# Five boundaries between the stages of a graph network: banks, halves, batches of three, early sums and warm transposes

**Profile.** One profiled execution on the slowest core, in us unless ns is written; L12 is line 12 of the kernel. 1 busy time (PEld: TensorE's weight loads), 2 busy tenths in 40 slices (PEclk: granted clock), 3 DMA queues, 4 the chain that ended last, 5 costly groups with the idle time before them and its releaser, 6 DMA issues.

```text
span 253.1 us, 4742 instructions; the slowest of 8 cores (252.1 to 253.1 us)
## 1 busy us (share of the span) xinstructions
PE 225.1 (89%) x1718; PEld 172.3 (68%) x1718; DVE 188.6 (75%) x483; ACT 162.1 (64%) x287; POOL 24.8 (10%) x58
## 2 busy tenths in 40 slices
PE   6889989989799878789985899989999999679991
PEld 6533423344454767689974799967888888469990
DVE  2799588999999784999984999820785424399955
ACT  2268599678886755499953698653412323559992
POOL 2500600000000032000130000310000000000051
PEclk9999799999999997999999999999999999999999
DMA  5896245000044000000000000000000000000002
GB/s 116 272 331 219 84 166 168 2 3 3 9 159 146 21 3 0 0 3 0 3 3 1 0 3 0 4 0 0 0 3 0 0 4 0 0 0 4 0 3 83
DMA packets 4759, 11.46 MB, mean 45 GB/s; under 512 B 384, under 2 KB 2432, under 8 KB 4608
## 3 DMA queue, kind: packets, MB, share of 16 engines
q1 hardware_dynamic: 4736, 11.16, 13.9%
HBM read 10.63 MB, written 0.52 MB: 44 GB/s over the span
## 4 chain that ended last, share of the span: by engine, by line
PE 52%; DVE 20%; ACT 13%; issue 12%; DMA 1%; POOL 1%; DVEq 0%; ACTq 0%; POOLq 0%; SPq 0%
PE psum L522 11%; PE psum L816 7%; PE psum L1134 5%; PE psum L499 5%; DVE gat_y L286 4%; PE psum L1162 3%; PE psum L1157 3%; DVE clip_high L697 3%; PE psum L246 3%; ACT att_wt L1219 3%; DVE att_wt L1331 2%; PE psum L619 2%; PE psum L257 1%; DMA x<-in_x 1%; ACT fc_o1T L627 1%
## 5 line engine op out<-in xcount | busy, mean ns | idle before, releaser
L1331 DVE SCALAR_TENSOR_TENSOR att_wt<-att_wt,clip_high 128x1024 f32<-128x1024 f32 x32 | 37.7, 1219 | 5.5 <-ACT att_wt L1219 5.5
L1219 ACT ACTIVATE att_wt<-psum,bounds 128x1024 f32<-128x1024 f32 x32 | 33.9, 1114 | 6.7 <-PE psum L1134 6.6
L522 PE MATMUL psum<-gat_H,gat_prT 128*128 128x128 f32 x256 | 31.4, 276 | 0.0
L522 PEld LDWEIGHTS psum<-gat_H,gat_prT 128*128 128x128 f32 x256 | 29.8, 192 | 0.1
L816 PE MATMUL psum<-fc_H,clip_high 128*128 128x257 f32 x128 | 28.8, 380 | 0.0
L499 PE MATMUL psum<-ident,gat_pr 128*128 128x128 f32 x192 | 25.2, 274 | 2.8 <-ACT gat_pr L432 2.8
L816 PEld LDWEIGHTS psum<-fc_H,clip_high 128*128 128x128 f32 x128 | 24.1, 190 | 3.3
L499 PEld LDWEIGHTS psum<-ident,gat_pr 128*128 128x128 f32 x192 | 21.5, 141 | 4.3 <-ACT gat_pr L432 4.3
L432 ACT ACTIVATE gat_pr<-gat_t,gat_shift 128x1024 f32<-128x1024 f32 x16 | 18.4, 1149 | 9.3 <-DVE gat_shift L306 8.0
L439 ACT ACTIVATE gat_prT<-psum 128x1024 f32<-128x1024 f32 x24 | 24.2, 1008 | 0.1
L286 DVE CUSTOM_DVE_ANT_0 gat_y<-gat_s2row,nbias 128x1024 f32<-128x1024 f32 x16 | 19.3, 1209 | 6.5 <-ACT gat_s2row L267 6.5
(11 more groups left out here) (171 smaller groups left out, 397.2 us busy)
## 6 DMA issues: line engine op xcount, KB each, us to landing
adj<-in_adjT SPq DMA_DIRECT2D x8, 512.0 KB, 8.1
adj<-in_adj SPq DMA_DIRECT2D x8, 512.0 KB, 3.3
later<-in_later SPq DMA_DIRECT2D x1, 1421.5 KB, 14.2
x<-in_x SPq DMA_DIRECT2D x2, 256.0 KB, 3.7
out_x<-x SPq DMA_DIRECT2D x4, 128.0 KB, 1.8
first<-in_first SPq DMA_DIRECT2D x1, 257.0 KB, 6.4
```

Source lines behind the costliest of these rows:

```text
L522: last = pe.matmul(self.acc(t), self.m["prT"][:, t % 2, j * P:(j + 1) * P], self.H[:, j, 0:F], start=(j == 0), stop=(j == NT - 1))
L1219: act.activation(self.wt[:, u % WT_RING, 2 * p:2 * p + 2, :], self.scores[:, 2 * p:2 * p + 2, :], ACT.Exp, bias=self.w["minus_clip"][:], s ...
L1331: dve.scalar_tensor_tensor(out=wt, in0=wt, scalar=LOWEST_WEIGHT, in1=high, op0=ALU.max, op1=ALU.min).then_inc(self.wt_made, 1)
```

**Timings so far.**

| | us |
|---|---|
| median of 3 runs (255.22 to 255.83) | 255.5 |
| the profiled execution | 254.96 |
| its span (slowest core) | 253.1 |
| PE busy | 225.1 (89%) |
| DVE busy | 188.6 (75%) |
| ACT busy | 162.1 (64%) |
| POOL busy | 24.8 (10%) |

**Computes.**

```python
h = relu(layernorm(x)); x = x + attention_layer(h, adj)   # 4 heads, clipped scores, softmax per chunk of 128
h = relu(layernorm(x)); x = x + elu(gat(h, adj, W, a))    # gat1
h = relu(layernorm(x)); x = x + gat(h, adj, W, a)         # gat2
h = relu(layernorm(x)); x = x + last(h)

def last(h):
    r = relu(h @ mlp1_w + b1)
    o = elu(_gat(r, None, W_fc, a_fc)) + r                # "fc", elu inside _gat and outside
    r2 = relu(o @ mlp2_w + b2)
    return relu(elu(_gat(r2, adj, W_hand, a_hand)) + r2)  # "hand"

def gat(h, adj, W, a):
    H = h @ W
    e = leaky_relu(H @ a[:D] + (H @ a[D:]).T, 0.2)
    return softmax(where(adj, e, -inf)) @ H
```

**Change tried.** Attention: the setup products are two jobs around unit 2's context products; three of the first four `vector_x` stand before the last sums; 16 warm transposes instead of 8 at its end, and in gat1's beginning 4 behind each of the first two turns in place of 8 behind `tensor_H`. gat2: one pair of prep banks for each pair of tiles, and turns issued one product earlier. gat1's last two tiles have their own statistics. fc: four `f1` products instead of two inside `tensor_cols`; its last tile goes through in two halves of 128 columns, its last pair by single tiles. hand: cut, second exp, sum and x of tiles 0 to 5 in batches of three, and the sum with `o2m1` on VectorE instead of GpSimd.

```diff
-        gat2 = Gat(c, "gat2", 1, "plain", x, x2, x3, norm2, gat_ps((6, 7), last=(0, 1)), w, nbias, shared)
+        gat2 = Gat(c, "gat2", 1, "plain", x, x2, x3, norm2, gat_ps((6, 7), (0, 1), (2, 3), (4, 5)), w, nbias, shared)
...
-                        nxt.tensor_products(pe, 0)
-                        for p in range(1, PAIRS):
-                            nxt.tensor_turn(pe, p)
-                            nxt.tensor_products(pe, p)
+                        for p in range(PAIRS):
+                            nxt.tensor_s2(pe, p)
+                            if p == PAIRS - 2:
+                                nxt.tensor_turn(pe, p + 1)
+                            nxt.tensor_H(pe, p)
+                            if p < PAIRS - 2:
+                                nxt.tensor_turn(pe, p + 1)
...
+            elif self.kind == "elu":
+                self.vector_x(dve, first)
+                norm.vector_stats(dve, first)
+                norm.vector_mean(dve, first)
+                self.vector_out(dve, second)
+                self.vector_x(dve, second)
+                norm.vector_stats(dve, second)
+                norm.vector_mean(dve, second)
+                norm.vector_eps(dve, first, second + 1)
+                for t in (first - 2, first - 1):
+                    norm.vector_scale(dve, t)
+                break
...
+        self.late[2] += [("setup", 1, 0)]
...
+            if k == 0:
+                for g in range(GATS):
+                    last = pe.matmul(dst[:, 2 * g:2 * g + 2], later[:, LATER[f"WT{g}"]], later[:, LATER[f"a{g}"]],
+                                     start=True, stop=True)
+            else:
+                for c in range(2):
+                    for e in range(2):
+                        last = pe.matmul(dst[:, 2 * c:2 * c + 2], wT[:, e, c * P:(c + 1) * P], a[:, e, :], start=(e == 0),
+                                         stop=(e == 1))
...
         self.vector_add(dve, 2, 2)
+        for t in range(X_EARLY):
+            self.vector_x(dve, t)
         job("sumsT", 4, 0)
...
-        for t in range(HALF_TILES):
+        for t in range(X_EARLY, HALF_TILES):
             self.vector_x(dve, t)
...
-        for _ in range(WARM):
+        for _ in range(2 * WARM):
             pe.transpose(self.psum[:, 7, 0:P], self.w["ident"], self.w["ident"])
...
             for p in range(2):
                 gat1.tensor_turn(pe, p)
+                for _ in range(WARM // 2):
+                    pe.transpose(psum[:, 7, 0:P], w["ident"], w["ident"])
                 gat1.tensor_s2(pe, p)
             for p in range(2):
                 gat1.tensor_H(pe, p)
-            for _ in range(WARM):
-                pe.transpose(psum[:, 7, 0:P], w["ident"], w["ident"])
...
             if t == HALF_TILES + 1:
-                self.tensor_f1(pe, 0, 2)
+                self.tensor_f1(pe, 0, HALF_TILES)
...
+    def vector_last(self, dve):
+        last = NT - 1
+        self.vector_rden(dve, last)
+        for c in range(2):
+            self.vector_v(dve, last, c)
+        self.vector_g2T(dve, last - 1)
+        for c in range(2):
+            self.vector_cut(dve, last, c)
+        for c in range(2):
+            self.vector_g(dve, last, c)
+        for c in range(2):
+            self.vector_g2T(dve, last, c)
...
         self.tensor_mlp2(pe, 2)
+        self.tensor_last_mlp2(pe, 0)
         self.tensor_gT(pe, NT - 1)
         hand.tensor_s2(pe, 2)
-        self.tensor_mlp2(pe, 3)
+        self.tensor_last_mlp2(pe, 1)
+        hand.tensor_last_s2(pe, 0, self.o2T_half)
         self.tensor_nat(pe, 2)
-        hand.tensor_s2(pe, 3)
+        hand.tensor_last_s2(pe, 1, self.o2T_made)
...
+        for c in range(2):
+            self.scalar_exp1(act, NT - 1, c)
+        for c in range(2):
+            self.scalar_exp2(act, NT - 1, c)
         hand.scalar_H(act, 1)
-        self.scalar_exp2(act, NT - 1)
         self.scalar_o2T(act, 2)
+        self.scalar_last_o2T(act, 0)
         hand.scalar_s2(act, 2)
-        self.scalar_o2T(act, 3)
+        self.scalar_last_o2T(act, 1)
+        hand.scalar_s2(act, 3)
         self.scalar_o2(act, 2)
-        hand.scalar_s2(act, 3)
...
-        for t in range(NT - 2):
-            if t == NT - 3:
-                self.vector_rden(dve, NT - 1)
-            self.vector_cut(dve, t)
-        for t in range(3):
-            self.vector_finish(dve, t)
-        self.vector_cut(dve, NT - 2)
-        for t in range(3, NT - 1):
-            self.vector_finish(dve, t)
-        self.vector_cut(dve, NT - 1)
-        self.vector_finish(dve, NT - 1)
+        self.vector_cut(dve, a0, a1)
+        rest(a0, a1)
+        self.vector_rden(dve, NT - 1)
+        self.vector_cut(dve, b0, b1)
+        rest(b0, b1)
+        self.vector_sum(dve, a0, a1)
+        self.vector_last_x(dve, a0, a1)
+        self.vector_cut(dve, NT - 2, NT - 1)
+        self.vector_sum(dve, b0, b1)
+        rest(NT - 2, NT - 1)
+        self.vector_last_x(dve, b0, b1)
+        self.vector_cut(dve, NT - 1, NT)
+        self.vector_sum(dve, NT - 2, NT - 1)
+        self.vector_last_x(dve, NT - 2, NT - 1)
+        rest(NT - 1, NT)
+        self.vector_sum(dve, NT - 1, NT)
+        self.vector_last_x(dve, NT - 1, NT)
```

More of the change, by code:

```diff
@@ L35 @@
 LAST = 2
+X_EARLY = 3
 ADJ_RING = 4
@@ L247, in tensor_s2, with tensor_last_s2 @@
                   stop=True).then_inc(self.s2_done, 1)
+    def tensor_last_s2(self, pe, q, half_made):
+        p, at = PAIRS - 1, q * P
+        pe.wait_ge(half_made, 1 if q == 0 else PAIRS)
+        mm = pe.matmul(self.prep(p)[0][:, at:at + P], self.w["s2_wide"][:, self.k, :],
+                       self.hT[:, p * PW + at:p * PW + at + P], start=True, stop=True)
+        if q == 1:
+            mm.then_inc(self.s2_done, 1)
     def tensor_H(self, pe, p):
@@ L327, in vector_finish, with vector_cut, vector_rest, vector_sum @@
                                      op0=ALU.add, op1=ALU.add).then_inc(self.x_out, 1)
[L328 to L341, removed]
+    def vector_cut(self, dve, t0, t1):
+        dve.wait_ge(self.ev_made, t1)
+        ev = self.m["ev"][:, t0:t1, :]
+        dve.tensor_scalar(ev, ev, 1.0, None, ALU.min).then_inc(self.cut_made, t1 - t0)
+    def vector_rest(self, dve, t0, t1, less, less_made):
+        dve.wait_ge(self.out_made, t1)
+        dve.wait_ge(less_made, (t1 + 1) // 2)
+        dve.tensor_tensor(self.m["part"][:, t0:t1, :], self.m["rv"][:, t0:t1, :], less[:, t0:t1, :],
+                          ALU.add).then_inc(self.rest_made, t1 - t0)
+    def vector_sum(self, dve, t0, t1):
+        part = self.m["part"][:, t0:t1, :]
+        dve.wait_ge(self.exp2_made, t1)
+        dve.wait_ge(self.rest_made, t1)
+        dve.tensor_tensor(part, part, self.m["ev"][:, t0:t1, :], ALU.add).then_inc(self.sum_made, t1 - t0)
+    def vector_last_x(self, dve, t0, t1):
+        x = self.x[:, t0:t1, :]
+        dve.wait_ge(self.sum_made, t1)
+        dve.scalar_tensor_tensor(out=x, in0=self.m["part"][:, t0:t1, :], scalar=0.0, in1=x, op0=ALU.max,
+                                 op1=ALU.add).then_inc(self.x_out, t1 - t0)
+    def vector_hand(self, dve, less, less_made):
         for t in range(NT):
@@ L349, in vector_hand @@
                 self.vector_rden(dve, t - 1)
-        for t in range(NT - 2):
-            if t == NT - 3:
-                self.vector_rden(dve, NT - 1)
-            self.vector_cut(dve, t)
-        for t in range(3):
-            self.vector_finish(dve, t)
-        self.vector_cut(dve, NT - 2)
-        for t in range(3, NT - 1):
-            self.vector_finish(dve, t)
-        self.vector_cut(dve, NT - 1)
-        self.vector_finish(dve, NT - 1)
+        rest = lambda t0, t1: self.vector_rest(dve, t0, t1, less, less_made)
+        (a0, a1), (b0, b1) = THREES
+        self.vector_cut(dve, a0, a1)
[15 more added lines that the diff above has]
+        self.vector_last_x(dve, NT - 1, NT)
     def vector(self, dve, before, after):
@@ L452, in scalar_outs, with scalar_exp2 @@
         act.activation(self.m["rv"][:, t, :], self.acc(t), ACT.Relu, scale=one).then_inc(self.out_made, 1)
[L454 to L458, removed]
+    def scalar_exp2(self, act, t0, t1):
+        act.wait_ge(self.cut_made, t1)
+        ev = self.m["ev"][:, t0:t1, :]
+        act.activation(ev, ev, ACT.Exp, bias=self.w["minus1"][:]).then_inc(self.exp2_made, t1 - t0)
     def scalar_hand(self, act):
@@ L467, in scalar_hand @@
         self.scalar_evacuate(act, NT - 1)
-        for t in range(3):
-            self.scalar_exp2(act, t)
+        for t0, t1 in THREES:
+            self.scalar_exp2(act, t0, t1)
         self.scalar_outs(act, NT - 2)
-        for t in range(3, NT - 1):
-            self.scalar_exp2(act, t)
+        self.scalar_exp2(act, NT - 2, NT - 1)
         self.scalar_outs(act, NT - 1)
-        self.scalar_exp2(act, NT - 1)
+        self.scalar_exp2(act, NT - 1, NT)
     def scalar(self, act, early, late):
@@ L536, in tensor @@
             late(t)
[L538 to L543, removed]
+THREES = ((0, 3), (3, 6))
```

(117 more changed lines are left out.)

**After the run.** The kernel now needs 1.4% more time.

The changed kernel is 1.4% slower, where 5.9 us less was forecast: 258.88 us median (258.72 to 259.3, 4 runs) against 255.67 us (255.22 to 255.96, 4 runs), ratio 1.0144 with a 95% interval of 1.0108 to 1.0181. The slowest core's span went from 253.1 to 257.5 us.

The account below looks back on a forecast made before the run. Chains of short operations running alone between overlapping stages were taken to set the time. Their savings, 1.5 + 1.5 + 1.4 - 0.4 + 1.3 + 0.6 = 5.9 us, gave 249.6 us, expected between 247.6 and 252.2 us.

Parts of the forecast that it names:

- theory A: Follow-up experiments: the all-reduce leaves its code behind, so the next execution's first affine select waits 11.08 us instead of 0.50 us.
- what each chain loses: Between stages: short operations run alone, and time taken off them comes off the end; 5.9 us in all.
- The way named for a slower result: Stage boundaries: quieter TensorE, low clock and later release by VectorE eat the gains, 256.5 us; chance of slower 0.03.
- Setup products split around a unit: Attention setup: the clock had fallen behind many two-column products; splitting them, half also fitting idle time, saves 1.5 us.
- Attention to gat1: Attention to first graph stage: three x move into idle, warm transposes no longer precede ready turns; 1.5 us saved together.
- gat1 to gat2: First to second graph stage: own banks for the last pair's turn and shorter statistics save 1.4 us.
- Four f1 products ahead of the columns: Fully connected stage: two more products ahead of the columns, and VectorE's chain later releases TensorE; loss 0.4 us.
- The last fc tile by halves: Fully connected stage's last tile: ten operations in series overlap when done by halves; 1.3 us saved.
- The end in batches of three: End: batching lets ScalarE's last cut through; wide operations and sums taken from GpSimd give some back; 0.6 us saved.

**Why the prediction was wrong.**

**Main cause.** The change moved eight small sums of the last stage from GpSimd to VectorE, and GpSimd's stream then ended with the partition all-reduce. In the profiled execution of that kernel the first affine select, which makes the identity, had 11.08 us of idle ahead of it on the slowest core instead of 0.50 us, with the 32 warm transposes and the first norm behind it. With one GpSimd sum of a single column put behind the all-reduce of the changed kernel, and nothing else, it took 249.62 us instead of 258.88 us and the wait was 0.50 us. The kernel before with only the eight sums moved took 266.09 us instead of 255.34 us: it reached the last stage 8.3 us late, and the sums, tile by tile on VectorE, cost 2.3 us in it. Eight memsets in place of the sum changed nothing (258.72 us); a plain copy in place of the all-reduce, which leaves out the maximum over the partitions, took the stall away (249.94 us).

What is being waited for is not shown. The idle is labelled "issue", so nothing that the profile shows ended it. A pair of MODIFY_POOL_CONFIG stands ahead of the all-reduce, another ahead of the first affine select and of the sums behind the all-reduce; what it sets is not in the traces. The idle shows where the pair of a sum or an affine select is the next one behind the pair of the all-reduce: 6.87 us between the all-reduce and the added sum inside one execution, 9.19 to 11.14 us ahead of the first affine select in the three kernels whose last pair is the all-reduce's (after, the one with the memsets, and before with the sums on VectorE). Where the last pair is that of sums, the affine select waited 0.50 us, and with the copy, which has no pair, 0.24 us. Up to that affine select GpSimd's operations are the same in all the kernels; that what differs there was left by the execution before is concluded from this, as a trace holds one execution. That the two kinds of operation need different code, as theory A has it, fits all of it and was not shown: a load of code is in no row, and the DMA queues for instructions show the same 23 packets on the slowest core of every kernel.

The wait was 6.87 us in mid-kernel and up to 11.14 us at the start. The DMA engines were busy for 0.01 of the stretch from 173.7 to 180.6 us in the kernel with the added sum, and for 0.53 and 0.89 of the first and second 6 us of after. That the start is dearer because x, the weights and adj are then being transferred is argued only.

**The step that failed** was the first: "the change adds almost no work, so I sum what each chain loses". It priced the move of the sums from GpSimd to VectorE as time in the last stage alone. Before, GpSimd idled 64.41 us ahead of those sums, behind the all-reduce, so a wait like the 6.87 us ahead of the added sum had room there; without those sums the wait showed at the start (11.08 us), where the warm transposes and the first norm stand behind GpSimd. The way named for a slower result, a lower clock at the boundaries, was wrong too: the clock rose, to 0.997 and more on all cores from 0.975 to 0.985.

**The terms of the sum**, each against the slowest cores of before (core 7) and after (core 4):

- Setup products split around a unit, 1.5 us forecast: 1.54 us measured on this core, but not because half of the products fits into idle time. Only two of the eight cores had lost the clock there before; the others already needed 7.96 us for the two units (21.02 to 28.98 us on core 0), against 8.05 us after. The windows of TensorE before show it, one stretch per line, the column behind busy being the granted clock (0.81 on cores 3 and 7; from 27 to 30 us alone it was 0.50 on these two and 1.00 on the six others):

```profile
core 0: us, PE busy (x), PEclk, DMA share, GB/s
24.00:33.00 9.00, 8.59 (x78) 1.00 0.34 118
...
core 3: us, PE busy (x), PEclk, DMA share, GB/s
24.00:33.00 9.00, 8.91 (x62) 0.81 0.30 107
...
core 7: us, PE busy (x), PEclk, DMA share, GB/s
24.00:33.00 9.00, 9.00 (x62) 0.81 0.30 103
```

  So all of it goes with the clock, on the cores that had lost it (9.59 us for the two units on core 7); the split gives nothing elsewhere. Cores 0, 2 and 4, which kept it there, ended at 252.1 to 252.3 us, 0.8 to 1.0 us ahead of core 7.
- Attention to gat1 (three x ahead of the sums, warm transposes moved), 1.5 us: 1.76 us. Before, the products there ran partly at the lower clock on every core (0.57 to 0.83 in the stretch from 93 to 101 us), after at 1.00 (90 to 98 us of the kernel with the one added sum). How much of the 1.76 us is clock and how much is the work taken off the chain is not separated.
- gat1 to gat2 (banks of their own, shorter statistics), 1.4 us: 0.84 us. The wait behind shared banks went as forecast, the last turn now starting 0.19 us behind its y (140.67 and 140.48 us) instead of 1.30 us (134.49 and 133.19 us). But that y came 0.27 us later, counted from gat1's first score, instead of earlier: GpSimd's power started 0.49 us behind the end of the sum it waits for (139.15 and 138.66 us) instead of 0.14 us (131.86 and 131.72 us), while VectorE scaled two other tiles. Why is not shown.
- Four f1 products ahead of the columns, a loss of 0.4 us: 0.35 us on this core, which was at the full clock there before (42.89 us from gat2's first score to fc's first weights, 43.24 us after). Five of the other cores had dropped to 0.83 from 170 to 180 us and needed 44.1 to 44.4 us before; they gained 0.9 us or more in this stretch.
- The last fc tile by halves, 1.3 us: 1.09 us.
- The end in batches of three, 0.6 us: 1.06 us. Tile by tile, the sums on VectorE made this stretch 2.3 us longer (32.72 us instead of 30.39 us); with them in batches and the last tile cut early it takes 29.33 us. How the 3.4 us between the two divide is not shown.

These make 5.9 us on the slowest core (1.54 + 1.76 + 0.84 - 0.35 + 1.09 + 1.06 = 5.94), and with the stall removed the whole kernel took 249.62 us where 249.6 us was forecast. So close a match is in part luck: gat1 to gat2 gave 0.56 us less than forecast and the end 0.46 us more, and the setup term holds on two cores only, while others gained in a stretch for which a loss was forecast; behind the first turn the cores gained 5.0 to 6.0 us each (from the kernel before to the one with the added sum). The chains were read well in the main, and what decided the result was outside all of them.

**What to carry to other kernels.**

Moving the last sums off GpSimd was no small matter here, as the partition all-reduce then ended its stream: the first affine select waited 11.08 us instead of 0.50 us. Look at what GpSimd runs first in an execution, and at the idle labelled "issue" ahead of it. Try one cheap GpSimd sum behind such an operation, at a time when GpSimd has nothing to do; here one sum of 128 elements was worth 9.3 us, and eight memsets in its place nothing (258.72 us). And for a gain in one stage look at all cores before pricing a clock that had fallen on the slowest only. And price operations that move to a busier engine: the eight sums, moved alone and tile by tile, cost 2.3 us on VectorE, where 0.5 us was expected.

**What the runs showed of the hardware.**

- The first affine select waited 0.50 us in the kernels whose GpSimd stream ends with sums (before and the one with the added sum), 0.24 us where it ends with the copy and holds no all-reduce, and 9.19 to 11.14 us where it ends with the all-reduce or with memsets behind it, on all eight cores of each. Memsets did not wait: they ran at once behind the all-reduce (182.98 us), and at 0.24 to 1.07 us in the executions whose affine select then stalled.
- The first ordinary operation behind the all-reduce waited 6.87 us and took 2.88 us for 128x1 elements, where the power of 128x2 elements took 0.70 us in the same stream. Behind the longer stall at the start of the changed kernel the first two operations took their usual time (0.28 and 1.05 us, 0.29 and 1.06 us before).
- TensorE did nothing in the first 12 us of the changed kernel. Its 32 warm transposes then ran from 12.59 us, ahead of the first turn, at a granted clock of 1.00 (12 to 19 us), and the mean clock of the whole execution was 0.999 on this core.
- The same program can lose the clock on some cores and keep it on others: in the kernel before, from 24 to 33 us, it was 0.81 on two cores and 1.00 on six.
